# A second place for half of the attention contexts, one place for the query parts, and a later turn for GpSimd's low parts

**Profiler page.** How to read it: one execution, slowest core, us unless ns; L and a number is a source line. 1 busy time by engine, 2 the same in 40 slices (tenths; PEclk the granted TensorE clock), 3 DMA queues, 4 the chain that set the end, 5 groups by cost and what they waited for, 6 DMA issues and landing times.

```text
span 1874.9 us, 25777 instructions
## 1 busy us (share of the span) xinstructions
PE 1648.5 (88%) x7792; PEld 1354.1 (72%) x7792; DVE 1189.6 (63%) x2731; ACT 994.7 (53%) x2952; POOL 1002.6 (53%) x1038
## 2 busy tenths in 40 slices
PE   8988888888888988888788888878999999999997
PEld 6866666766766767666676667767878777887885
DVE  5425666666757756666656665765786766776635
ACT  4446565555546656556555555654644545544412
POOL 2347555655656656565655566664605544555513
PEclk9999999989999999999999999998999999999999
DMA  9965444434343644365343435343613234333302
GB/s 306 308 218 171 133 141 133 142 114 135 118 158 102 197 146 130 121 199 164 116 147 116 139 112 166 110 128 108 212 42 117 84 126 142 102 117 124 110 17 90
DMA packets 174169, 260.51 MB, mean 139 GB/s; under 512 B 15568, under 2 KB 132432, under 8 KB 174032
## 3 DMA queue, kind: packets, MB, share of 16 engines
q1 hardware_dynamic: 174032, 258.86, 42.5%
HBM read 169.67 MB, written 89.13 MB: 138 GB/s over the span
## 4 chain that ended last, share of the span: by engine, by line
PE 62%; DVE 11%; issue 8%; ACT 7%; DMA 6%; POOL 4%; SPq 1%; ACTq 0%; DVEq 0%; POOLq 0%
PE ps L724 18%; PE ps L663 17%; PE ps L800 9%; PE ps L819 5%; PE ps L711 4%; PE ps L678 4%; PE ps L638 4%; DMA code_sb_late<-codes 3%; DVE probs L1164 2%; ACT pair_value_late L915 2%; DVE pair_value_mid L1149 2%; DVE probs L1159 2%; ACT o_parts L830 1%; PE ps L680 1%; DVE c_sb L1077 1%
## 5 line engine op out<-in xcount | busy, mean ns | idle before, releaser
L663 PE MATMUL ps<-xc,wc 128*128 128x512 f32 x1680 | 456.4, 411 | 100.5 <-DVE c_sb L1077 55.9
L724 PE MATMUL ps<-wo_parts,o_parts 128*128 128x512 f32 x1536 | 400.7, 413 | 58.6 <-issue 58.5
L663 PEld LDWEIGHTS ps<-xc,wc 128*128 128x128 f32 x1680 | 314.6, 196 | 176.5 <-issue 82.7
L724 PEld LDWEIGHTS ps<-wo_parts,o_parts 128*128 128x128 f32 x1536 | 305.2, 201 | 135.3 <-issue 68.9
L800 PE MATMUL ps<-x_parts,ffn_w 128*128 128x512 f32 x1344 | 309.6, 389 | 0.0
L1074 DVE TENSOR_TENSOR o_parts<-ps,o_parts 128x512 fp32r<-128x512 f32 x128 | 88.2, 691 | 331.2 <-ACT o_parts L830 331.2
L800 PEld LDWEIGHTS ps<-x_parts,ffn_w 128*128 128x128 f32 x1344 | 252.2, 188 | 52.2
L942 ACT ACTIVATE probs<-probs,neg_max 128x128 f32<-128x128 f32 x512 | 199.2, 396 | 138.2 <-DVE neg_max L1169 138.0
L1373 POOL TENSOR_TENSOR hid<-hid_f,hid 128x512 fp32r<-128x512 f32 x56 | 101.6, 1836 | 252.9 <-ACT hid L830 252.9
L830 ACT ACTIVATE o_parts<-ps 128x512 fp32r<-128x512 f32 x128 | 75.5, 591 | 294.8 <-PE ps L724 284.3
L1373 POOL TENSOR_TENSOR wc<-w_raw,wc 128x256 fp32r<-128x256 f32 x120 | 88.3, 736 | 180.3 <-ACT wc L830 180.0
(11 more groups left out here) (81 smaller groups left out, 2696.5 us busy)
## 6 DMA issues: line engine op xcount, KB each, us to landing
qk_scr<-c_sb SPq DMA_DIRECT2D x160, 256.0 KB, 3.7
qk_raw<-qk_scr SPq DMA_DIRECT2D x64, 640.0 KB, 4.3
v_parts<-v_scr SPq DMA_DIRECT2D x192, 128.0 KB, 3.6
ffn_w<-ffn_parts SPq DMA_DIRECT2D x21, 1024.0 KB, 8.5
w_raw<-w_units SPq DMA_DIRECT2D x40, 512.0 KB, 4.9
v_scr<-v_stage SPq DMA_DIRECT2D x32, 512.0 KB, 4.6
wo_raw<-w_o SPq DMA_DIRECT2D x64, 256.0 KB, 4.7
ffn_parts<-w_split_late SPq DMA_DIRECT2D x49, 256.0 KB, 2.8
```

Source lines behind the costliest of these rows:

```text
L663: mm = nc.tensor.matmul(to, wc[:, slot, s, k, :], xc[:, slot, m, k, :], start=(slot in (0, 1, 3) and k == 0 and n == 0), stop=(k == 1 and ...
L724: mm = nc.tensor.matmul(Y, o_parts[:, s, h, tt * P:(tt + 1) * P], wo_parts[:, (HQ * gq + h) % WO_RING, m, :], start=(h == 0 and k == 0), s ...
```

**Timings so far.**

| What | Value |
|---|---|
| Time, median of 3 executions | 1877.12 us (1872.4 to 1878.45) |
| Time of the profiled execution | 1876.96 us |
| Span of the profiled execution | 1874.9 us |
| TensorE matmuls, busy | 1648.5 us (88%) |
| VectorE, busy | 1189.6 us (63%) |
| GpSimd, busy | 1002.6 us (53%) |
| ScalarE, busy | 994.7 us (53%) |
| Chain that ended last, by engine | PE 62%, DVE 11%, issue 8%, ACT 7%, DMA 6%, POOL 4% |
| Mean granted clock of TensorE | 0.961 of full speed |

**Reference program.**

```python
q = (x @ wq.T).reshape(B, N, N_Q, HD).transpose(0, 2, 1, 3)      # 32 heads of 128
k = (x @ wk.T).reshape(B, N, N_KV, HD).transpose(0, 2, 1, 3)     # 8 heads
v = (x @ wv.T).reshape(B, N, N_KV, HD).transpose(0, 2, 1, 3)
s = jnp.einsum('bhgnd,bhmd->bhgnm', qg, k) * scale               # masked: j <= i, i - j < 64
p = jax.nn.softmax(s, axis=-1)
o = jnp.einsum('bhgnm,bhmd->bhgnd', p, v)
x = layernorm(x + o.transpose(0, 2, 1, 3).reshape(B, N, N_Q * HD) @ wo.T)
h = silu(x @ Wg.T) * (x @ Wu.T)                                  # Wg, Wu, Wd from NF4 codes
x = layernorm(x + h @ Wd.T)
```

**Change tried.**

1. `o_parts`, the split contexts, has three half-places and not two: first halves always go to place 0, second halves to place 1 or 2 in turn. ScalarE's copy of step n's second half then waits for the projection of step n-2's second half, and no longer for that of n-1.
2. `q_parts` has one place and not two, and its two halves are split on their own: the key and the first query half at the end of a step, the second query half early in the next.
3. `c_sb` has a buffer for each of the four result quadrants, where two of them shared one.
4. GpSimd makes the low weight part of a product after the next product and not after the same one; the last sum of weights moves from slot 2 to slot 3; the scaling of a middle chunk moves to the next step; keys' and first queries' low parts move to the end of the step ahead.
5. SyncE issues the load of the output weights ahead of the queries' load, and the parking of a middle chunk and its scales' load at place 2 and not at place 1.

```diff
-                c_sb = sb("c_sb", [P, 3, 512], F32, st)
+                c_sb = sb("c_sb", [P, 4, 512], F32, st)
-                q_parts = [sb(f"q_parts{n}", [P, 2, 2, NB, P], F32R, st) for n in range(2)]
+                q_parts = sb("q_parts", [P, 2, 2, NB, P], F32R, st)
-                o_parts = sb("o_parts", [P, 2, HQ, N], F32R, st)
+                o_parts = sb("o_parts", [P, 3, 2, HQ, P], F32R, st)
+        def o_half(n, bp):
+            return o_parts[:, bp * (1 + n % 2), :, :, :]
...
 # SyncE, in the loop over steps
                     if place == 1:
                         if n in MID_STEPS[:-1]:
                             load_codes(MID_CHUNK[n] + 1)
+                        if n in WO_STEPS:
+                            load_wo(n + 2)
                         if n + 2 < STEPS:
                             load_qk(n + 2)
-                        if n in WO_STEPS:
-                            load_wo(n + 2)
+                    if place == 2:
                         if n in MID_STEPS:
                             mid_chunk(MID_CHUNK[n])
                         elif n == MID_STEPS[-1] + 1:
                             park(MID - 1)
-                    if place == 2:
                         if n + 1 < STEPS:
                             load_v(n + 1)
...
 # ScalarE
-            def split_qk(n):
+            def split_q(n, c):
+                if n > 0:
+                    act.wait_ge(scores_done, 2 * (n - 1) + c + 1)
+                copy(q_parts[:, HI, c, :, :]..., qk_raw[:, 2 * c:2 * c + 2, :]...).then_inc(qk_hi, 1)
+            def split_kq(n):
                 act.wait_ge(qk_loaded, 16 * n + 16)
                 if n >= 2:
                     act.wait_ge(scores_done, 2 * (n - 2) + 2)
+                copy(k_parts[n % 2][:, HI, :], qk_raw[:, 4, :]).then_inc(qk_hi, 1)
+                split_q(n, 0)
...
             def split_context(n, halves):
                 for bp in halves:
                     act.wait_ge(ctx_done, 2 * n + bp + 1)
-                    if n > 0:
-                        act.wait_ge(y_done, 2 * (n - 1) + bp + 1)
+                    if n > bp:
+                        act.wait_ge(y_done, 2 * (n - 1 - bp) + bp + 1)
...
                     split_probs(n - 1)
+                if n + 1 < STEPS:
+                    split_q(n + 1, 1)
                 if n < STEPS:
                     exps(n, 0)
...
                 if n + 2 < STEPS:
-                    split_qk(n + 2)
+                    split_kq(n + 2)
...
 # VectorE
             def combine(r, quad, kept, copies):
                 dve.wait_ge(s_copied, 3 * r + copies)
-                if quad == C22:
-                    dve.wait_ge(c_stored[C11], 16 * r + 16)
-                elif r > 0:
-                    dve.wait_ge(c_stored[C22 if quad == C11 else quad], 16 * r)
+                if r > 0:
+                    dve.wait_ge(c_stored[quad], 16 * r)
...
 # GpSimd
             def after(p):
+                r, slot = divmod(p - 1, SLOTS)
+                if p > 0 and r + 1 < R and slot not in BY_DVE:
+                    split_w(r + 1, slot)
                 r, slot = divmod(p, SLOTS)
                 if r + 1 < R:
                     if slot == 0:
                         sums_w(r + 1)
-                    if slot == 2:
+                    if slot == 3:
                         last_sum_w(r + 1)
-                    if slot not in BY_DVE:
-                        split_w(r + 1, slot)
...
+            split_kq(1)
             for n in range(STEPS):
                 if n + 1 < STEPS:
-                    split_qk(n + 1)
+                    split_q(n + 1, 1)
                 placed(0)
+                if n - 1 in MID_STEPS:
+                    scale(MID_CHUNK[n - 1])
                 normalize(n, 0)
                 placed(1)
                 normalize(n, 1)
                 placed(2)
                 placed(3)
                 if n in WO_STEPS:
                     split_wo(*WO_STEPS[n])
+                if n + 2 < STEPS:
+                    split_kq(n + 2)
                 placed(4)
-                if n in MID_STEPS:
-                    scale(MID_CHUNK[n])
```

More of the change, by code:

```diff
@@ L65 @@
 QUADS = ((0, 0), (1, 1), (0, 1), (1, 0))
-BUFFER = (0, 0, 1, 2)
 UNITS = []
@@ L424, in store_quad @@
                 sp.dma_start(qk_scr[b0:b0 + 2, :, UNITS[u][c], :].rearrange("b p n -> p b n"),
-                             c_sb[:, BUFFER[quad], :].rearrange("p (b n) -> p b n", b=2)).then_inc(c_stored[quad], 16)
+                             c_sb[:, quad, :].rearrange("p (b n) -> p b n", b=2)).then_inc(c_stored[quad], 16)
             def load_xs(slot):
@@ L677, in scores @@
                     ws = WINDOW_START[j]
-                    nc.tensor.matmul(score[:, j, :, :], q_parts[n % 2][:, HI, c, j, :],
+                    nc.tensor.matmul(score[:, j, :, :], q_parts[:, HI, c, j, :],
                                      k_parts[n % 2][:, :, ws:ws + P], start=True, stop=False)
-                    mm = nc.tensor.matmul(score[:, j, 0, :], q_parts[n % 2][:, LO, c, j, :],
+                    mm = nc.tensor.matmul(score[:, j, 0, :], q_parts[:, LO, c, j, :],
                                           k_parts[n % 2][:, HI, ws:ws + P], start=False, stop=True)
@@ L723, in project_out @@
                     for k, (s, m) in enumerate(PASSES):
-                        mm = nc.tensor.matmul(Y, o_parts[:, s, h, tt * P:(tt + 1) * P],
+                        mm = nc.tensor.matmul(Y, o_half(n, tt)[:, s, h, :],
                                               wo_parts[:, (HQ * gq + h) % WO_RING, m, :], start=(h == 0 and k == 0),
@@ L888, in after @@
                         act.wait_ge(c_stored[C21], 16 * r)
-                    copy(c_sb[:, BUFFER[C21], :], W_BANK["a"]).then_inc(c21_done, 1)
+                    copy(c_sb[:, C21, :], W_BANK["a"]).then_inc(c21_done, 1)
                 if r + 1 < R:
@@ L918, in pair_values @@
                     pair.then_inc(pairs_ready, 1)
-            def split_qk(n):
-                i = n % 2
+            def split_q(n, c):
+                if n > 0:
+                    act.wait_ge(scores_done, 2 * (n - 1) + c + 1)
+                copy(q_parts[:, HI, c, :, :].rearrange("p j (h q) -> p j h q", h=2),
+                     qk_raw[:, 2 * c:2 * c + 2, :].rearrange("p h (j q) -> p j h q", j=NB)).then_inc(qk_hi, 1)
+            def split_kq(n):
                 act.wait_ge(qk_loaded, 16 * n + 16)
@@ L953, in split_context @@
                     act.wait_ge(ctx_done, 2 * n + bp + 1)
-                    if n > 0:
-                        act.wait_ge(y_done, 2 * (n - 1) + bp + 1)
-                    copy(o_parts[:, HI, :, bp * P:(bp + 1) * P].rearrange("p h (k q) -> p k h q", k=2),
+                    if n > bp:
+                        act.wait_ge(y_done, 2 * (n - 1 - bp) + bp + 1)
+                    copy(o_half(n, bp)[:, HI, :, :].rearrange("p h (k q) -> p k h q", k=2),
                          CTX[bp].rearrange("p (k h q) -> p k h q", k=2, h=HQ)).then_inc(o_hi, 1)
@@ L994, in _ @@
                 if p == SLOTS * rounds_of(0) + 6:
-                    split_qk(0)
-            split_qk(1)
+                    split_kq(0)
+                    split_q(0, 1)
+            split_kq(1)
             for n in range(STEPS + 2):
@@ L1107, in combine @@
                 dve.wait_ge(s_copied, 3 * r + copies)
-                if quad == C22:
-                    dve.wait_ge(c_stored[C11], 16 * r + 16)
-                elif r > 0:
-                    dve.wait_ge(c_stored[C22 if quad == C11 else quad], 16 * r)
-                add(c_sb[:, BUFFER[quad], :], W_BANK["c" if quad == C11 else "b"], s_sb[:, kept, :]).then_inc(c_added, 1)
+                if r > 0:
+                    dve.wait_ge(c_stored[quad], 16 * r)
+                add(c_sb[:, quad, :], W_BANK["c" if quad == C11 else "b"], s_sb[:, kept, :]).then_inc(c_added, 1)
             def after(p):
@@ L1184, in split_context @@
                     dve.wait_ge(o_hi, 2 * n + bp + 1)
-                    view = [o_parts[:, s, :, bp * P:(bp + 1) * P].rearrange("p h (k q) -> p k h q", k=2) for s in (HI, LO)]
+                    view = [o_half(n, bp)[:, s, :, :].rearrange("p h (k q) -> p k h q", k=2) for s in (HI, LO)]
                     low(view[LO], CTX[bp].rearrange("p (k h q) -> p k h q", k=2, h=HQ), view[HI]).then_inc(o_lo, 1)
@@ L1437, in scale, with split_q, split_kq @@
                 tensor(split[:, LO, :].bitcast(F32R), scaled_value, split[:, HI, :], ALU.subtract).then_inc(w_split_ready, 1)
-            def split_qk(n):
-                i = n % 2
-                pool.wait_ge(qk_hi, 3 * n + 1)
[L1442 to L1447, removed]
+            def split_q(n, c):
+                pool.wait_ge(qk_hi, 3 * n + 2 + c)
+                hi, lo = (q_parts[:, s, c, :, :].rearrange("p j (h q) -> p j h q", h=2) for s in (HI, LO))
+                tensor(lo, qk_raw[:, 2 * c:2 * c + 2, :].rearrange("p h (j q) -> p j h q", j=NB), f32(hi),
+                       ALU.subtract).then_inc(qk_lo, 1)
```

(4 more changed lines are left out.)

**Effect.** New time over old: 0.8753, so faster.

| | before | after |
|---|---|---|
| Time, median of 4 executions each | 1876.2 us | 1641.38 us (1638.85 to 1645.68) |
| Ratio, 95% interval | | 0.8753 [0.8728, 0.8777] |
| Span of the profiled execution | 1874.9 us | 1640.4 us |
| TensorE matmuls busy | 1648.5 us (88%) | 1574.4 us (96%) |
| TensorE idle (span less busy) | 226.4 us | 66.0 us |

The kernel takes 12.5% less time. The span fell by 234.5 us: 160.4 us of it is idle time of TensorE, and 74.1 us is shorter busy time of the same 7792 matmuls.

What follows compares the result with a forecast made beforehand. The prediction took TensorE to bound the kernel, with gaps in the attention. It took 112 us of waits and 15 us for the clock off: 1877 - 127 = 1750 us, range 1705 to 1810 us.

Steps and rivals of the forecast that it cites:

- One wait behind four: Attention: four TensorE waits, together 187 us, traced to ScalarE's second-half context copy idling 3.59 us for the projection.
- Six tenths of the waits: TensorE's four waits, 187 us together: six tenths of them, 112 us, were counted as gone.
- The clock, 15 us: TensorE's matmuls: fewer gaps bring the clock closer to 0.99; 15 us added, estimated from about 990 us of matmuls.
- Smaller holds that don't end last: GpSimd's later turns and the buffer for each quadrant: they take away only smaller holds; no size given.
- The other side: One query place and earlier scaling on GpSimd turn probabilities 3 us a step late, ending near 1890 us; slower 0.04.

**Why the prediction was right in its cause and wrong in its size.**

The prediction was 1750 us, a gain of 127 us, and the kernel took 1641.38 us, a gain of 234.8 us. The main cause of the measured outcome is the second place for the second context half. With the two context halves and the one query place changed and all else as before, the kernel took 1656.01 us, 218 us under the 1874.02 us of before; with everything changed but the contexts' place it took 1859.66 us, only 14 us under it. The two results fit together: 218 + 14 = 232 us is within 3 us of the 234.8 us that the whole change gave (1876.2 to 1641.38 us).

**One wait behind four.** The prediction traced four waits of TensorE, named in the profile after ScalarE, VectorE and "issue", to one: ScalarE could not copy a new context half until the projection had read the old one. This was right. With the wait put back, the four, which had been 58.5, 55.9, 41.2 and 31.1 us, came back as 60.1, 47.5, 41.7 and 29.1 us; with the places for contexts and queries alone they fell to 7.0, 20.1, 8.1 and 5.9 us. The mechanism is the strict order of each engine. TensorE issued the projection late in the step; ScalarE stood 284.3 us in all for it; VectorE stood 331.2 us for ScalarE's copies; and then TensorE stood for either. With the places alone the first of these waits is gone and the second is 63.6 us. The Trainium skill, page "Perfetto Trace Analysis", section "Tensor Engine Instruction (MATMUL, LD_WEIGHTS)", calls ScalarE's and VectorE's queues strictly first in, first out; this trace agrees, with ScalarE's 284.3 us of idle time at that copy.

**Six tenths of the waits.** The prediction counted 112 us, six tenths of the four waits, as gone. This term of the sum was too low: of 186.7 us 149.4 us went, eight tenths, and smaller waits brought the fall of TensorE's idle time to 160.4 us. One reason given for the discount, that VectorE would be nearly full in steps with a merge, did not hold: VectorE is at 120.68 of 150 us in the attention; over the steps in which a merge ran it is at 79% on average, and at 96% in the fullest of them; and its merge of 3.94 us now runs beside TensorE's work. The other, that the first rounds have no contexts, held for little: of the 37.3 us that stayed 9.9 us lie in the first 200 us.

**The clock, 15 us.** The prediction added 15 us for a clock nearer to full speed. This was the term with the largest relative error: the busy time of the same 7792 matmuls fell by 74.1 us. By the granted clock, (1 - 0.961) × 1874.9 = 73 us of full-speed time were withheld before and (1 - 0.991) × 1640.4 = 15 us after, so up to 58 us of the 74 us are accounted for by it, as an estimate. That counts idle time at the lower level too; the same sum over TensorE's busy time alone, in stretches of 1 us, gives 62 and 10 us, a difference of 52 us. The other 16 to 22 us were not split further and their cause stays open. The rows at hand had the price already: five hundredths between 0.94 and 0.99, times 990 us of matmuls, is 50 us, and I had entered 15 us with no row for the rate. The kernel before shows where it went: after a gap of 3.40 us the granted clock was 0.51 and six matmuls took 2.90 us in place of 1.53 us. The Trainium skill, page "TensorE: Matmul & The Clock Gate", section "Terms", prices throttled time by the share of the clock that is withheld; the estimate of 58 us goes by the same rule, and the 74.1 us measured is somewhat more. The two terms of the sum were thus 160.4 and 74.1 us where it had 112 and 15 us, and together they are the whole fall of the span. With the places for contexts and queries alone they were already 153.9 and 68.6 us.

**Smaller holds that don't end last.** The prediction put GpSimd's later turns and the buffer for each quadrant at nothing, and did not speak of the order of the loads. Half right. GpSimd's later turns brought nothing: with its whole order as before the kernel took 1639.85 us, the same as the full change. But the buffer for each quadrant and the loads' order, neither of which has a term in the sum, brought some 8 us each: the places with the four buffers took 1648.14 us, the places with the changed order of loads 1647.59 us, against 1656.01 us with neither.

**The other side.** The feared cost, that one place for the queries and the scaling ahead of GpSimd's normalization make the turning of the probabilities late by 3 us a step, did not come. Its price of "near 1890 us" has no working: 3 us in each of 64 steps are 192 us, which set against the forecast gain of 127 us would have ended near 1942 us. In the changed kernel the turning waits for nothing that the profile shows, and TensorE waits 1.3 us in all for row maxima.

**What to carry to other kernels.**

When several waits of the bottleneck engine have different names, look for one wait further up, on an engine that works in strict order: here 284.3 us of ScalarE's idle time at one copy stood behind eight tenths of them, and a third half-sized buffer, with room made for it, took these away at once. Price idle time of TensorE with the clock that it loses as well, from the granted clock of that stretch against that of a stretch without gaps. Idle time of an engine off the path, even hundreds of microseconds of it on GpSimd here, may in part be the shadow of the same wait, and reordering that engine brought nothing here: GpSimd's waits for ScalarE's and VectorE's weight parts fell from 362.2 to 156.3 us with the places alone, its own order unchanged.

**What the runs showed of the hardware.**

The clock's share was larger than I had expected. In the kernel before, one gap of 2.54 us left the next six matmuls at 1.62 us; a second one of 3.40 us, which began 3.4 us after the first had ended, was followed by about 7 us at the lower level, within the 8 us from 768 to 776 us, with twelve matmuls at 4.42 us in place of 2.89 us. Over the kernel the gaps that went were 160.4 us as such and the busy time that went with them 74.1 us, so each microsecond of TensorE's idle time that was removed gave nearly half a microsecond more.
